# Two inner buffers and a written-out order for the last eight tiles, and ternary passes moved within a block, in a cross-attention and mixture-of-experts kernel

## The diff under test

The last eight tiles use two sets of buffers in turn: odd tiles from 25 on take the inner values, integers and turned integers from memory of the first expert weights (`w1h`), and two other PSUM banks for gate and up. The loops over the last steps are replaced by a written-out list of operations on SyncE's queue, ScalarE, VectorE and TensorE; the late down products and turned probabilities get PSUM banks of their own. GpSimd's loop is unchanged. In all blocks VectorE's third and fourth split move behind the ternary passes. One step of the routing is written as two calls in place of one, with the same instruction and wait.

```diff
+TAIL = NBLK - TILE0 - 1
+LATE, LATE_DOWN = 14, 23
...
         hqT = sb("hqT", [P, KH, P], BF16, s2)
+        hh_b = w1h[:, 0:2, :].rearrange("p a n -> p (a n)").bitcast(F32)
+        hq_b = w1h[:, 2, :].bitcast(BF16)
+        hqT_b = w1h[:, 3, :].bitcast(BF16).rearrange("p (k n) -> p k n", k=KH)
...
+        down_late_ps = ps[:, 2, 0:D]
+        probsT_late = ps[0:M, 3, 0:TPU * P]
...
+        def second(t):
+
+            return t > TAIL and (t - TAIL) % 2 == 1
+
+        def inner_of(t):
+            return hh_b if second(t) else hh[:]
+
+        def integers_of(t):
+            return hq_b if second(t) else hq[:]
+
+        def turned_of(t):
+            return hqT_b if second(t) else hqT[:]
+
+        def gate_of(t):
+            return ps[:, 0, :] if second(t) else gate_ps
+
+        def up_of(t):
+            return ps[:, 1, :] if second(t) else up_ps
...
                 if t:
-                    sp.wait_ge(down_mm, t)
-                sp.dma_start_transpose(out=hqT[:], in_=hq[:]).then_inc(hqT_made[t % 2], 16)
+                    sp.wait_ge(down_mm, t if t <= TAIL else t - 1)
+                sp.dma_start_transpose(out=turned_of(t), in_=integers_of(t)).then_inc(hqT_made[t % 2], 16)
...
-
-                dst = half_of(hh, half)
+            def rectified(t, half):
+
                 if t:
-                    act.wait_ge(hq_made, t)
+                    act.wait_ge(hq_made, t if t <= TAIL else t - 1)
                 act.wait_ge(gate_mm, 2 * t + half + 1)
-                a.activation(dst, gate_ps, ACT.Relu).then_inc(relu_made, 1)
+                a.activation(half_of(inner_of(t), half), gate_of(t), ACT.Relu).then_inc(relu_made, 1)
+
+            def squared(t, half):
+
+                dst = half_of(inner_of(t), half)
                 act.wait_ge(relu_made, 2 * t + half + 1)
                 a.activation(dst, dst, ACT.Square).then_inc(relu2_made, 1)
+
+            def relu_squared(t, half):
+
+                rectified(t, half)
+                squared(t, half)
...
-            def rounded(t):
+            def scaled_inner(t):
 
                 k, j = divmod(t, TPU)
                 act.wait_ge(h_scale, t + 1)
-                a.activation(hh[:], hh[:], ACT.Identity, bias=magic[:, 0:1], scale=hm[k % 2][:, 3, j:j + 1])\
+                a.activation(inner_of(t), inner_of(t), ACT.Identity, bias=magic[:, 0:1], scale=hm[k % 2][:, 3, j:j + 1])\
                  .then_inc(h_round, 1)
+
+            def integers(t):
+
+                free = t - 1 if t <= TAIL else t - 2
                 if t:
-                    act.wait_ge(hqT_made[(t - 1) % 2], 16 * ((t - 1) // 2) + 16)
+                    act.wait_ge(hqT_made[free % 2], 16 * (free // 2) + 16)
                 act.wait_ge(h_round, t + 1)
-                a.activation(hq[:], hh[:], ACT.Identity, bias=unmagic[:, 0:1]).then_inc(hq_made, 1)
+                a.activation(integers_of(t), inner_of(t), ACT.Identity, bias=unmagic[:, 0:1]).then_inc(hq_made, 1)
+
+            def rounded(t):
+
+                scaled_inner(t)
+                integers(t)
...
-            for n in range(NBLK, STEPS):
...
+            rectified(24, 0)
+            squared(24, 0)
+            rectified(24, 1)
+            squared(24, 1)
+            xT3_out(14)
+            rectified(25, 0)
+            squared(25, 0)
+            norm4(13)
+            exps3(14)
+            rectified(25, 1)
+            probsT3_out(14)
+            squared(25, 1)
+            scaled_inner(24)
+            integers(24)
+            rectified(26, 0)
+            scaled_inner(25)
+            norm3(15)
+            squared(26, 0)
+            rectified(26, 1)
+            xT3_out(15)
+            squared(26, 1)
+            integers(25)
+            rectified(27, 0)
+            squared(27, 0)
+            norm4(14)
+            exps3(15)
+            rectified(27, 1)
+            squared(27, 1)
+            probsT3_out(15)
+            scaled_inner(26)
+            integers(26)
+            scaled_inner(27)
+            integers(27)
+            rectified(28, 0)
+            squared(28, 0)
+            rectified(28, 1)
+            squared(28, 1)
+            rectified(29, 0)
+            squared(29, 0)
+            norm4(15)
+            rectified(29, 1)
+            scaled_inner(28)
+            squared(29, 1)
+            integers(28)
+            rectified(30, 0)
+            squared(30, 0)
+            rectified(30, 1)
+            scaled_inner(29)
+            squared(30, 1)
+            integers(29)
+            rectified(31, 0)
+            squared(31, 0)
+            rectified(31, 1)
+            squared(31, 1)
+            scaled_inner(30)
+            integers(30)
+            scaled_inner(31)
+            integers(31)
...
-                if more:
-                    split(n + 1, 2)
-                    split(n + 1, 3)
...
                     tern_clipped(2 * QUANTS.index(n))
                     tern_clipped(2 * QUANTS.index(n) + 1)
+                if more:
+                    split(n + 1, 2)
+                    split(n + 1, 3)
...
+            x3(13)
+            ln4_stats(13)
+            gated(24, 0)
+            gated(24, 1)
+            inner_scale(24)
+            max3(14)
+            gated(25, 0)
+            row_scales(13)
+            row_integers(13)
+            ln3_stats(15)
+            gated(25, 1)
+            inner_scale(25)
+            o.clear()
+            x3(14)
+            ln4_stats(14)
+            inner_factors(13)
+            gated(26, 0)
+            x4(23)
+            gated(26, 1)
+            inner_scale(26)
+            max3(15)
+            gated(27, 0)
+            row_scales(14)
+            row_integers(14)
+            gated(27, 1)
+            o.clear()
+            inner_scale(27)
+            x3(15)
+            ln4_stats(15)
+            inner_factors(14)
+            x4(24)
+            gated(28, 0)
+            gated(28, 1)
+            inner_scale(28)
+            row_scales(15)
+            gated(29, 0)
+            row_integers(15)
+            inner_factors(15)
+            o.clear()
+            x4(25)
+            gated(29, 1)
+            inner_scale(29)
+            x4(26)
+            gated(30, 0)
+            gated(30, 1)
+            inner_scale(30)
+            gated(31, 0)
+            x4(27)
+            gated(31, 1)
+            inner_scale(31)
+            x4(28)
+            o.clear()
+            x4(29)
+            x4(30)
+            x4(31)
...
-            def widened(t, half):
+            def half_products(t, half, dst, w, drained, done):
 
                 k, j = divmod(t, TPU)
                 if t == 0 and half == 0:
                     pe.wait_ge(tern_back, 16 * 3)
                 if half == 0:
                     pe.wait_ge(xqT_made[k % 2], 16 * (k // 2) + 16)
+                if t <= TAIL or half:
+                    used = 2 * t + half
+                elif t == TAIL + 1:
+                    pe.wait_ge(hid_made, NBLK * PAIRS)
+                    used = 0
+                else:
+                    used = 2 * t - 2
+                if used:
+                    pe.wait_ge(drained, used)
                 cols = slice(half * HALF, (half + 1) * HALF)
-                for dst, w, drained, done in ((gate_ps, wgT, relu_made, gate_mm), (up_ps, wuT, h_made, up_mm)):
-                    if t or half:
-                        pe.wait_ge(drained, 2 * t + half)
-                    for c in range(KD):
-                        last = mm(dst, xqT[:, j, c, :], w[:, c, cols], c == 0, c == KD - 1)
-                    last.then_inc(done, 1)
+                for c in range(KD):
+                    last = mm(dst, xqT[:, j, c, :], w[:, c, cols], c == 0, c == KD - 1)
+                last.then_inc(done, 1)
+
+            def gate(t, half):
+                half_products(t, half, gate_of(t), wgT, relu_made, gate_mm)
+
+            def up(t, half):
+                half_products(t, half, up_of(t), wuT, h_made, up_mm)
+
+            def widened(t, half):
+
+                gate(t, half)
+                up(t, half)
...
+            def turn_probs_late(k):
+
+                pe.wait_ge(probs3, k + 1)
+                pe.wait_ge(by_made, NBLK)
+                pe.wait_ge(probsT3, k)
+                for j in range(TPU):
+                    last = tr(probsT_late[:, j * P:(j + 1) * P], pr3[:, j, :], ident[:])
+                last.then_inc(probsT3_mm, 1)
+
+            def down_late(t):
+
+                pe.wait_ge(hqT_made[t % 2], 16 * (t // 2) + 16)
+                pe.wait_ge(hid_made, NBLK * PAIRS)
+                pe.wait_ge(xo_made, t)
+                for c in range(KH):
+                    last = mm(down_late_ps, turned_of(t)[:, c, :], wdT[:, c, :], c == 0, c == KH - 1)
+                last.then_inc(down_mm, 1)
...
+            gate(24, 1)
+            turn3(14)
+            gate(25, 0)
+            up(24, 1)
+            scores3(14)
+            up(25, 0)
+            gate(25, 1)
+            up(25, 1)
```

(83 more changed lines are left out.)

## The computation

```python
x = x + _L0_xattn_ref(_layernorm(x), ctx, W, b)               # x: 4 x 1024 x 256, ctx: 4 x 77 x 256
x = x + _L0_ffn_ref(_layernorm(x), w_router, w1, b1, w2, b2)  # 8 experts, top 2, 256 -> 1024 -> 256, gelu
x = x + _L1_xattn_ref(ctx, ctx, _layernorm(x), Wk, Wv, bv, Wq, bq, Wo, bo)
x = x + _L1_ffn_ref(_layernorm(x), w_gate, w_up, w_down)

def act_quant(x):                                   # forward value
    scale = 127.0 / jnp.clip(jnp.max(jnp.abs(x), axis=-1, keepdims=True), EPS, None)
    return jnp.clip(jnp.round(x * scale), -128.0, 127.0) / scale

def weight_quant(w):
    scale = 1.0 / jnp.clip(jnp.mean(jnp.abs(w)), EPS, None)
    return jnp.clip(jnp.round(w * scale), -1.0, 1.0) / scale

def bitlinear(x, w):
    return act_quant(x) @ weight_quant(w).T

def _L1_ffn_ref(x, w_gate, w_up, w_down):           # 256 -> 1024 -> 256
    h = jnp.square(jax.nn.relu(bitlinear(x, w_gate))) * bitlinear(x, w_up)
    return bitlinear(h, w_down)
```

## Baseline

| | |
|---|---|
| time before, median of 3 runs | 832.91 us (832.23 to 833.1) |
| the profiled execution | 833.76 us, its span 831.9 us |
| busy in the span | TensorE 85%, VectorE 68%, ScalarE 62%, GpSimd 43% |
| mean granted clock of TensorE | 0.877 |
| TensorE busy, 300 to 740 us | 438.63 of 440 us |
| last scatter of a block (GpSimd) | 755.42 us to 757.01 us |

### Profiler output for the unedited kernel

The page is one execution under the profiler, slowest core; times in us unless marked ns, Lnnn a source line. Parts: engine busy times, 40 slices in busy tenths (PEclk is TensorE's granted clock), DMA queues, the critical chain, the costliest instruction groups (busy, mean ns, idle before and its releaser), DMA issues.

```text
span 831.9 us, 18238 instructions
## 1 busy us (share of the span) xinstructions
PE 708.8 (85%) x5240; PEld 562.4 (68%) x5240; DVE 567.6 (68%) x1663; ACT 514.1 (62%) x992; POOL 360.5 (43%) x644
## 2 busy tenths in 40 slices
PE   5675776761998999999999999999999999986763
PEld 4554665651887778888887888878888788764421
DVE  3769888763555543455688778778778877876762
ACT  4677666430434344545777877877877877766753
POOL 1533777767123133445453535535445354454110
PEclk9796555555999999999999999999999999998765
DMA  7646576233487656324343434436454354343222
GB/s 246 202 153 200 171 217 212 94 118 115 109 203 185 150 104 114 52 44 70 54 84 71 79 71 79 84 59 84 84 79 72 71 90 72 60 71 68 48 57 51
DMA packets 154573, 88.29 MB, mean 106 GB/s; under 512 B 104924, under 2 KB 149615, under 8 KB 154481
## 3 DMA queue, kind: packets, MB, share of 16 engines
q1 hardware_dynamic: 139889, 67.95, 33.3%
q0 software_dynamic: 14304, 18.92, 13.2%
q10 hardware_dynamic: 288, 0.27, 0.1%
HBM read 33.50 MB, written 31.32 MB: 78 GB/s over the span
## 4 chain that ended last, share of the span: by engine, by line
PE 64%; DVE 15%; ACT 7%; issue 5%; POOL 4%; DMA 4%; SPq 1%; ACTq 0%; DVEq 0%; POOLq 0%
PE ps L1352 62%; DMA xa<-in_x 2%; PE ps L1355 2%; DVE nt L988 2%; DVE stat L963 2%; POOL x_rows L624 1%; ACT hh L875 1%; ACT hq L880 1%; POOL sent L596 1%; DVE nt L994 1%; ACT xn L688 1%; DMA hqT<-hq 1%; ACT xn L678 1%; DVE rows L1017 1%; DVE hh L1237 1%
## 5 line engine op out<-in xcount | busy, mean ns | idle before, releaser
L624 POOL DMA_INDIRECT x_rows<-by,meta x78 | 125.4, 1608 | 289.4 <-ACT by L817 263.6
L1352 PE MATMUL ps<-bxT,w1h 128*128 128x256 f16 x1248 | 209.4, 275 | 13.9 <-issue 8.3
L1352 PE MATMUL ps<-w2h,hidh 128*128 x624 | 171.5, 275 | 0.0
L1352 PE MATMUL ps<-bxT,w1l 128*128 128x256 f16 x624 | 171.4, 275 | 0.0
L1352 PE MATMUL ps<-w2l,hidh 128*128 x624 | 171.1, 274 | 0.0
L1352 PE MATMUL ps<-w2h,hidl 128*128 x624 | 171.0, 274 | 0.0
L806 ACT ACTIVATE hid<-ps,bcols 128x256 f32<-128x256 f32 x312 | 126.8, 469 | 47.9 <-PE ps L1352 43.1
L1159 DVE CAST hidh<-hid 128x512 f16<-128x512 f32 x156 | 69.0, 442 | 115.3 <-PE ps L1352 64.4
L1352 PEld LDWEIGHTS ps<-bxT,w1h 128*128 x1248 | 120.9, 98 | 36.5 <-issue 14.9
L1161 DVE TENSOR_TENSOR hidl<-hid,hidh 128x512 f16<-128x512 f32 x156 | 108.1, 693 | 5.4
L596 POOL DMA_INDIRECT sent<-rows,x_slot x64 | 67.0, 1046 | 40.9 <-DVE x_slot L1069 22.1
(11 more groups left out here) (193 smaller groups left out, 1294.7 us busy)
## 6 DMA issues: line engine op xcount, KB each, us to landing
stage<-in_L_ffn_w SPq DMA_DIRECT2D x32, 512.0 KB, 5.3
xa<-in_x SPq DMA_DIRECT2D x8, 512.0 KB, 4.6
x_rows<-xa SPq DMA_DIRECT2D x8, 512.0 KB, 6.4
xe_all<-x_rows SPq DMA_DIRECT2D x16, 256.0 KB, 2.9
out<-xe_all SPq DMA_DIRECT2D x16, 256.0 KB, 2.4
sent<-zrow SPq DMA_DIRECT2D x9, 265.0 KB
xe_all<-in_L_ffn_w_gate SPq DMA_DIRECT2D x4, 512.0 KB, 5.5
xe_all<-in_L_ffn_w_up SPq DMA_DIRECT2D x4, 512.0 KB, 4.5
```

Source lines behind the costliest of these rows:

```text
L624: g.indirect_dma_start(x1_rows, bass.IndirectOffsetOnAxis(tail_ids(meta[n % 2][:], U32)[:, h, :], 0), by[:, h, :], None, compute_op=ALU.ad ...
L1352: return nc.tensor.matmul(out_, lhsT, rhs, start=first, stop=last)
```

## Timing with the edit

Run time went down by 2.3%.

The change took the kernel from 833.0 to 813.99 us (medians of 4 runs each, 813.51 to 814.43 after); the ratio is 0.9772, 95% interval 0.9755 to 0.9789. The profiled execution after took 813.51 us, its span is 811.7 us.

A forecast was written before the change was run, and what follows sets the result against it. The prediction took latency to bound the last tiles and ScalarE's wait for clipped ternary weights to delay TensorE earlier. 832.9 - 15 (tail) - 4 (ternary passes) = 813.9; predicted 814 us, 80% range 805 to 825.

The forecast's parts named there:

- both terms: Two savings forecast: 15 us in the stretch of the last tiles, 4 us where the ternary passes stand.
- 15 us from the tail: Last tiles, between 752 and 824 us: two tiles in work would cut 72 us to 57.
- 4 us from the ternary passes: Ternary passes moved to where VectorE waits for the narrow product: 4 of TensorE's 5.6 us of waits saved.
- the old tail was bound by latency, with every engine partly idle: Last tiles: TensorE, VectorE and ScalarE busy only 45.3, 48.4 and 46.3 us of 72.
- a second set of buffers is what lets one tile's products and Relu run while the other is reduced and rounded: Last tiles: one inner buffer makes Relu wait for the previous tile's integers, 8.36 us per tile; a second set allows overlap.
- the new tail would take 57 of the old 72 us: Stretch from 752 to 824 us: VectorE's 48 us as floor, not expected to be reached; 57 us taken.
- the way of the last units: Units 14 and 15 must pass attention, GpSimd's Newton steps and turning of their integers before tiles 28 to 31 start.
- the ternary passes held ScalarE, its Gelu and so TensorE: Before: ScalarE waits 19.7 us for clipped weights, its next Gelu comes late, TensorE waits 5.6 us for ScalarE.
- 4 of the 5.6 us in which TensorE waited for ScalarE would come back: Ternary stretch: moving the passes to VectorE's wait for the narrow product would save 4 us of TensorE's waits.
- what is saved early reaches the end: From the ternary stretch to the tail TensorE is full, so time saved there reaches the kernel's end.

The follow-up runs named there:

- the new tail alone: Changed kernel with VectorE's third and fourth split put back ahead of the ternary passes: 822.34 us, ratio 0.9869 to the kernel before.

## Review

### Why the prediction was right in its total and wrong in both terms

**The total, 814 us against 813.99 measured, came from two errors that cancelled.** The forecast took 15 us from the tail and 4 us from the ternary passes. With the new tail alone the time fell by 10.6 us (832.93 to 822.34); with only VectorE's third and fourth split moved behind the ternary passes, the ternary move, it fell by 8.1 us (832.93 to 824.86). That the sum came out to the microsecond is luck. The kernel is faster because two tiles are in work at once behind the last block, and because TensorE no longer pauses for ScalarE while the ternary weights are made.

**That the old tail was bound by latency, with every engine partly idle: right.** TensorE, VectorE and ScalarE were busy 45 to 48 us of the 72 us behind the last block, and the last tiles came every 8.36 us, of which ScalarE needed 4.9. The main cause of the faster tail is that two tiles are now in work: the last integers passes start 5.00 and 3.42 us apart, and the 72 us are 60.4.

**That a second set of buffers is what lets one tile's products and Relu run while the other is reduced and rounded: the step that failed in its reason.** With the second set kept and the old loops put back the kernel took 825.22 us, as long as with the old tail and one set (824.86 us, both with the ternary move). Its tiles used the buffers in turn and still came every 8.22 us. The buffers make the written order possible; the order makes the time. By the chain that ended last in that run, what has to move is the place of the next tile's Relu in ScalarE's program: ahead of this tile's rounding, which waits for VectorE's scale. The page Perfetto Trace Analysis of the Trainium skill (section Optimization Strategy) says that a gap repeating in the same form can mean too few buffers for the next tile. Here the gap repeated, the buffer was added, and the gap stayed (8.36 us a tile with one set, 8.22 with two); the measurement decides.

**That the new tail would take 57 of the old 72 us: mis-sized, it is 60.4.** The floor was rightly read as VectorE's 48 us (47.6 after). The term that missed is the time above the floor: 9 us forecast, 12.8 us measured. It lies in three places. In the first 10 us behind the last block VectorE is idle 2.9 us; the chain that ended last runs there through GpSimd's scatter and Newton steps, which is the way of the last units that the forecast named. From 753 to 790 us of the kernel after it is idle only 4.2 of 36.7 us, with the last units' statistics, scales and integers in the same queue as the tiles' products and maxima: there VectorE's own work is the limit. In the last 13.7 us it is idle 5.7 us, where one result waits for the next, and this the forecast did not price. With half of each tile's maximum left out on VectorE, 0.53 us per tile, the kernel took 810.47 us, 3.5 us less than with the change: most of VectorE's work in the tail now counts in full.

**That the ternary passes held ScalarE, its Gelu and so TensorE: right, shown by a run of its own.** In the old order ScalarE stood up to 7.1 us in front of ternary weights that VectorE clipped only after two splits, and these wait for TensorE's narrow product. With only ScalarE's rounding of those weights moved one block later in the old kernel, and VectorE as it was, the time fell from 833.2 to 825.08 us, as far as with the ternary move alone. The page PSUM — Partial Sum Buffer of the Trainium skill (section Engine vs sequencer instructions) calls the queues of these engines strict FIFO; the 7.1 us for which the ready work behind the rounding stood still agree.

**That 4 of the 5.6 us in which TensorE waited for ScalarE would come back: mis-sized, it was 8.1.** Those waits showed less than TensorE lost. First, the profile counts a wait from the modelled end of the last matmul, 0.27 us after its start, while these matmuls follow each other at 0.11 us: the three pauses are 2.56, 1.94 and 1.95 us from start to start, less three times 0.11 that is 6.1 us. Second, the longest pause was followed by matmuls at half the clock. The lines of the kernel before: the first matmul after that pause, two pairs behind it, and the busy row of three microseconds from 0.5 us behind its start.

```profile
265.87 0.41 PE L1352 MATMUL ps<-bxT,w1h 128*128 128x256 f16 x2 [2.28 <-ACT hid L806]
...
268.44 0.42 PE L1352 MATMUL ps<-w2l,hidh 128*128 x1
268.65 0.42 PE L1352 MATMUL ps<-w2h,hidl 128*128 x1
...
270.07 0.27 PE L1352 MATMUL ps<-w2h,hidl 128*128 x1
270.18 0.27 PE L1352 MATMUL ps<-w2h,hidh 128*128 x1
```

```profile
266.40:269.40 3.00, 3.00 (x16) 2.13 (x15) 1.58 (x3) 1.73 (x5) 2.70 (x2) 0.50 1.05 321
```

In three microseconds at a granted clock of 0.50, which is 1.2 of 2.4 GHz, the matmuls follow each other at 0.21 us in place of 0.11. That did the work of about one and a half, and with the partly slow moments on either side some 1.6 us were lost. 6.1 + 1.6 = 7.7 us, by this working, against 7.8 us between the blocks' marks of the two traces and 8.1 us by the run. The page TensorE: Matmul & The Clock Gate of the Trainium skill (section What's actually happening) says that the slow rate is the default and activity releases it; the rows agree, 0.42 us a matmul behind the pause and 0.27 us after some work.

**That what is saved early reaches the end: right.** The lead of 8.6 us after block 6 was 8.65 us at block 38, with TensorE full between.

### What to carry to other kernels

Before adding a buffer, look at which instruction stands waiting at the head of the engine's queue: here a second buffer helped only when the next tile's work was written ahead of the instruction that waits, and moving that instruction may be enough by itself, as the rounding of the weights showed. When waits are taken out of a stretch, add up the busiest engine's work including the side work in its queue; at nearly full it becomes the new limit, and the gain stops there. Price a pause of TensorE from block to block, not from the wait column alone, and split a forecast's terms by runs of each part, since two wrong terms can make a right sum.

### What was not expected of the hardware

A wait of 2.28 us of a full TensorE was followed by 3 us at half the granted clock, while two waits of 1.67 us in the same kernel were not: in those stretches (278 to 283 and 291 to 294 us) the granted clock stayed at 1.00. The transposing DMA of one tile's integers took 3.05 us as the last of the changed kernel and 4.65 us for tile 30 in the run with half of the maximum left out, where the median of 28 such transfers was 3.1 us; which transfers it shared the engines with was not traced.
